# Moving the third of four sums to ScalarE and GpSimd in 14 slots of a state-space and feed-forward kernel

## The chip, the cores and the metric

The kernel runs on one core of a Trainium2 chip. Its time is the device time of one execution in microseconds; the median of three executions of the kernel before is 2763.37 us (2761.09 to 2766.05). The rows below come from a further execution, taken with the hardware profiler: 2765.08 us, with a span of 2763.3 us from the first instruction to the last.

## The reference, cut to what matters

One layer over 2048 tokens of 1024 values. A recurrent branch (2048 channels, 16 states a channel) and a feed-forward branch with 4-bit weights are computed from the same normalised input and multiplied:

```
xn = layernorm(x)
# recurrent branch, for each token t, channel d, state n
state[d, n] = state[d, n] * exp(dt[t, d] * A[d, n]) + dt[t, d] * u[t, d] * B[t, n]
y[t, d]     = sum over n of state[d, n] * C[t, n]            # the sum over the 16 states
s = ((y + u * D) * silu(gate)) @ W_out.T
# feed-forward branch
h = silu(xn @ Wg) * (xn @ Wu);  g = silu(h @ Wd + low-rank part)
out = x + s * g
```

The change touches how the sum over n is made, `y += state * C`, while the product `h @ Wd` (the down product) runs beside it.

## The kernel before, in words

After a first stage that makes projections and dt, the second stage runs 256 slots in order, s = 0 to 255. A slot is one state n of one step (`step, n = divmod(s, 16)`); a step is 512 tokens of 512 channels, held as J = 4 groups of 128 channels. Each slot does the same chain for the recurrence:

- GpSimd makes the input product `inj` for four channel groups in one instruction (L1653), into a ring of four slots. Its iteration e makes the product for slot e, once slot e - 4 has been transposed.
- ScalarE makes the four decay factors with `exp(s, j)` (L1377), into two PSUM banks in turn: each exp waits for the scan that read the bank before.
- VectorE runs four scans `scan(s, j)` (L1517), one a channel group, over 512 tokens.
- One slot later TensorE transposes the result, `turn(s, t)` for t = 0 to 3 (L1703), four 128x128 transposes each, into two PSUM banks in turn (`turned[t % 2]`, named xtp_turned in the rows). After each turn the 512 columns are multiplied by C as a per-token weight and added to `ysum[:, step % 2, t, :]`.
- The first three sums of a slot (ADDS = 3) are made by VectorE in one instruction each, `add_up(s, t)` (L1535; L1529 for n = 0). The fourth is split: ScalarE multiplies into the buffer `ev` (`weigh`, L1415), and GpSimd adds `ev` to ysum (L1665).
- Before the next turn may overwrite a bank, its reader must have finished: `turn` waits for the semaphore s_sum (VectorE's sums) or s_ev (ScalarE's products). `weigh` waits for s_acc (GpSimd's adds), since there is one `ev`.

Feed-forward work is put between these in a fixed, hand-written order, slot by slot. Slots 150 to 213 hold the down product: 16 token tiles of four slots, q = (s - 150) % 4. TensorE runs 24, 24, 24 and 14 matmuls (L1773) in q = 0, 1, 2, 3, a quarter of them behind each turn, and the low-rank product for the next tile (L1787, 43 small matmuls) at the end of q = 3. In q = 0 ScalarE and VectorE turn that into the factor `ha` (L1481, L1587). Even slots have a scaling on VectorE (L1562), odd ones the gate (L1450 on ScalarE, L1580 on VectorE). In q = 1 TensorE also transposes one group of finished ysum back (L1714), and VectorE adds the skip term (L1544); GpSimd later multiplies by the gate (L1679) and forms the low half of the result (L1684), ScalarE the high half (L1420). For n = 8 to 11 GpSimd also multiplies u by dt for the next step (L1660). All engines issue their instructions in program order, so an instruction that waits holds back everything behind it on its engine.

Of the kernel before, what the change touches and what calls it, by code (L numbers as in the profile page):

```python
# [27 lines left out]
ALU = mybir.AluOpType  # L28
ACT = mybir.ActivationFunctionType
# [3 lines left out]
L, H, DI, N, R, K, I, LR = 2048, 1024, 2048, 16, 64, 4, 2752, 32  # L33
T = 512
# [13 lines left out]
LEAD = 1  # L48
# [34 lines left out]
def mixer_kernel(nc, x, win, convw, convb, wx, wdt, bdt, alog, dskip, wout, gu_q, g_scale, u_scale,  # L83
# [3 lines left out]
    with whole:  # L87
# [47 lines left out]
        def region(base, first, shape, dt=F32):  # L135
            size = 1
            for a in shape:
                size *= a
            words = size if dt != F16 else size // 2
            view = base[:, first:first + words]  # L140
            if dt != F32:
                view = view.bitcast(dt)
            if len(shape) == 2:
                view = view.rearrange("p (a b) -> p a b", b=shape[1])
            elif len(shape) == 3:
                view = view.rearrange("p (a b c) -> p a b c", b=shape[1], c=shape[2])
            return view, first + words
# [847 lines left out]
        with ExitStack() as st:  # L995
# [33 lines left out]
            fb, at = region(xa32, 0, (2, T))  # L1029
            exd, at = region(xa32, at, (2, T))  # L1030
            fo, _ = region(xa32, 0, (FX, T))
            xo, _ = region(work, 2304, (FX, T))

            def us_of(step, j):
# [34 lines left out]
            def pieces(s):  # L1069

                m = s - FF0 + C
                if m < 0 or m > UNITS - C:
                    return (), ()
                if m == UNITS - C:
                    return (m, m + 1), (m + 2, m + 3)
                return (m,), ()

            def down_slot(s):
                return divmod(s - DOWN0, 4) if DOWN0 <= s < DOWN0 + 4 * TT else (None, None)
# [45 lines left out]
            def atleast(eng, s_, count):  # L1125
                if count > 0:
                    eng.wait_ge(s_, LEAD + count)

            with nc.Block() as block:
# [239 lines left out]
                def _(act):  # L1369
# [31 lines left out]
                    def high(k):  # L1401
# [3 lines left out]
                        atleast(act, s_hs[k % 2], k // 2 * 16)  # L1405
                        act.activation(hh[:, k % 2, 0, :], hb[:, :], ACT.Copy).then_inc(s_hi, 1)

                    def weigh(s):
                        step, n = divmod(s, N)
                        act.wait_ge(s_turn, LEAD + s * TPC + TPC)  # L1410
                        if n == 0:
                            atleast(act, s_yt, (step - 1) * J)
                        else:
                            atleast(act, s_acc, step * (N - 1) + n - 1)
                        act.activation(ysum[:, step % 2, ADDS, :] if n == 0 else ev[:, :], turned[ADDS % 2][:, :],  # L1415
                                       ACT.Copy, scale=cT[:, step // G * TPC + ADDS, n:n + 1]).then_inc(s_ev, 1)

# [9 lines left out]
                    for s in range(SLOTS):  # L1427
# [55 lines left out]
                        if ffn(k + 1):  # L1483
                            i, p = unit(k + 1)
                            act.wait_ge(s_g, LEAD + k + 2)
                            act.wait_ge(s_gsc, LEAD + 1)
                            act.activation(bank[(2 * k + 3) % 3][:, :], bank[(2 * k + 3) % 3][:, :], ACT.Copy,
                                           scale=gsc[:, 0, i:i + 1]).then_inc(s_scg, 1)
                        if s:
                            weigh(s - 1)  # L1490
                        exp(s + 1, 1)
# [16 lines left out]
                def _(v):  # L1508
# [12 lines left out]
                    def add_up(s, t):  # L1521
                        step, n = divmod(s, N)
                        dst = ysum[:, step % 2, t, :]
                        weight = cT[:, step // G * TPC + t, n:n + 1]
                        v.wait_ge(s_turn, LEAD + s * TPC + t + 1)
                        if n == 0:
                            if t == 0:
                                atleast(v, s_yt, (step - 1) * J)
                            v.tensor_scalar(dst, turned[t % 2][:, :], weight, None, ALU.mult).then_inc(s_sum, 1)  # L1529
                        else:  # L1530
                            if t < ADDS:
                                v.wait_ge(s_sum, LEAD + (s - 1) * ADDS + t + 1)
                            else:
                                v.wait_ge(s_acc, LEAD + step * (N - 1) + n - 1)
                            v.scalar_tensor_tensor(dst, turned[t % 2][:, :], weight, dst, ALU.mult, ALU.add  # L1535
                                                   ).then_inc(s_sum, 1)

# [16 lines left out]
                    for s in range(SLOTS):  # L1554
# [30 lines left out]
                        if s in HA_SLOT:  # L1585
                            v.wait_ge(d_hah, LEAD + HA_SLOT.index(s) + 1)
                            v.tensor_tensor(ha[LR:2 * LR, :], back[LR:2 * LR, 0:P], ha[LR:2 * LR, :], ALU.subtract  # L1587
                                            ).then_inc(d_hal, 1)
                        if s:
                            add_up(s - 1, 2)  # L1590
                        if ffn(k):
                            v.wait_ge(s_lu, LEAD + k + 1)
# [34 lines left out]
                def _(pool):  # L1627
# [6 lines left out]
                    for e in range(SLOTS + 6):  # L1634
                        half, odd = divmod(e + EARLY, 2)
                        if odd == 0 and EARLY <= half < 2 * DT:
                            gate_low(half, gr[:, :])
                        if e - 4 in WO_AT:
                            w = WO_AT.index(e - 4)
                            pool.wait_ge(w_hi, LEAD + w + 1)  # L1640
                            pool.tensor_tensor(wol[:, :], wor[:, :], woh[:, :], ALU.subtract).then_inc(w_lo, 1)
# [19 lines left out]
                                                   ).then_inc(s_dub, 1)  # L1661
                        step, n = divmod(e - 4, N)
                        if 0 <= e - 4 < SLOTS - 1 and n:
                            pool.wait_ge(s_ev, LEAD + e - 4 + 1)
                            pool.tensor_tensor(ysum[:, step % 2, ADDS, :], ysum[:, step % 2, ADDS, :], ev[:, :],  # L1665
                                               ALU.add).then_inc(s_acc, 1)
                        k = e - 4 - FF0
# [24 lines left out]
                def _(pe):  # L1692
                    def turn(s, t):
                        if t == 0:
                            pe.wait_ge(s_scan, LEAD + s * J + J)
                        if t == 1:
                            atleast(pe, s_ev, s)
                        elif t:
                            pe.wait_ge(s_sum, LEAD + s * ADDS + t - 1)
                        else:  # L1700
                            atleast(pe, s_sum, s * ADDS)
                        for j in range(J):
                            mm = pe.transpose(turned[t % 2][:, j * P:(j + 1) * P],  # L1703
                                              inj[:, s % RING, j, t * P:(t + 1) * P], ident[:, :])
                        mm.then_inc(s_turn, 1)

                    def y_back(step, j, dst):
                        if j == 0:
                            pe.wait_ge(s_sum, LEAD + (step + 1) * N * ADDS + (step == STEPS - 1))
                            if step < STEPS - 1:  # L1710
                                pe.wait_ge(s_acc, LEAD + (step + 1) * (N - 1))
                        atleast(pe, s_yev, step * J + j)
                        for t in range(TPC):
                            mm = pe.transpose(dst[:, t * P:(t + 1) * P], ysum[:, step % 2, t, j * P:(j + 1) * P],  # L1714
                                              ident[:, :])
                        mm.then_inc(s_yt, 1)
# [247 lines left out]
```

## Time and profile before

| | us |
|---|---|
| median of three runs (range) | 2763.37 (2761.09 to 2766.05) |
| the profiled execution | 2765.08 |
| its span | 2763.3 |
| TensorE busy | 2658.4 (96%) |
| VectorE busy | 2402.0 (87%) |
| GpSimd busy | 1982.7 (72%) |
| ScalarE busy | 1584.3 (57%) |

Busy times are the union of an engine's instruction records. They are averages over stages with different limits, so the rows further down are taken from the stretch where the down product runs, from about 1830 to 2330 us in the span. In the rows PE is TensorE, DVE is VectorE, ACT is ScalarE and POOL is GpSimd.

### The profile page before, as it was taken

How to read it: one execution, taken by the hardware profiler on the slowest of the kernel's cores; microseconds unless marked ns; L12 is line 12 of the kernel's file. 1: busy time of each engine (PE TensorE's matmuls, PEld its weight loads, DVE VectorE, ACT ScalarE, POOL GpSimd, SP SyncE). 2: the span in 40 equal slices, each digit the busy share in tenths (PEclk: the TensorE clock that was granted, in tenths of full speed). 3: DMA queues.
4: the chain of work that ended last, by engine and by line, in shares of the span. 5: the costliest groups of instructions: out<-in, count | busy, mean ns of one | idle time of the engine just before them, and what ended most of it. 6: DMA issues, size and time to landing. Idle time of an engine off the chain costs nothing.

```text
span 2763.3 us, 41632 instructions
## 1 busy us (share of the span) xinstructions
PE 2658.4 (96%) x14980; PEld 1530.1 (55%) x14980; DVE 2402.0 (87%) x2914; ACT 1584.3 (57%) x2643; POOL 1982.7 (72%) x943
## 2 busy tenths in 40 slices
PE   6999999799999999999999999989999998999999
PEld 3545555355555555555555555556666665555644
DVE  5988877699999998888888888899999999999920
ACT  4454645666666667777776776654555555445500
POOL 2311223288999988889897988788889888999811
PEclk9999999999999999999999999999999999999999
DMA  7755477255555545454544444665555658667541
GB/s 250 235 179 193 134 272 205 101 164 193 162 172 174 168 125 166 130 161 123 170 129 142 139 143 132 180 200 117 158 150 127 162 129 243 169 178 190 150 127 57
DMA packets 338797, 449.09 MB, mean 163 GB/s; under 512 B 170592, under 2 KB 181088, under 8 KB 334496
## 3 DMA queue, kind: packets, MB, share of 16 engines
q1 hardware_dynamic: 338592, 446.43, 54.8%
q8 instruction: 120, 1.97, 0.3%
q14 instruction: 85, 0.70, 0.1%
HBM read 312.39 MB, written 133.96 MB: 162 GB/s over the span
## 4 chain that ended last, share of the span: by engine, by line
PE 35%; DVE 28%; issue 11%; POOL 3%; DMA 3%; ACT 1%; DVEq 0%; SPq 0%; POOLq 0%; ACTq 0%
DVE inj L1517 15%; DVE ysum L1535 9%; PE main_bank L1745 6%; PE main_bank L1747 6%; PE xtp_turned L1703 6%; PE main_bank L1821 4%; PE misc_bank L1747 3%; PE misc_bank L1745 3%; PE misc_bank L1821 2%; DMA h_s<-work 2%; POOL inj L1653 2%; DVE work L1569 1%; DMA gs_s<-work 1%; PE main_bank L1756 1%; DVE us L1544 1%
## 5 line engine op out<-in xcount | busy, mean ns | idle before, releaser
L1653 POOL TENSOR_TENSOR inj<-dd,bb 128x2048 f32<-128x2048 f32 x255 | 1156.1, 4534 | 235.3 <-PE xtp_turned L1703 233.5
L1703 PE MATMUL xtp_turned<-ident,inj 128*128 128x128 f32 x4096 | 628.6, 277 | 45.1 <-DVE inj L1517 34.7
L1517 DVE TENSOR_TENSOR_SCAN inj<-ssm_decay,carry,inj 128x512 f32<-128x512 f32 x512 | 656.4, 1282 | 2.5 <-ACT ssm_decay L1377 2.4
L1517 DVE TENSOR_TENSOR_SCAN inj<-main_decay,carry,inj 128x512 f32<-128x512 f32 x512 | 653.6, 1277 | 0.5 <-ACT main_decay L1377 0.3
L1703 PEld LDWEIGHTS xtp_turned<-ident,inj 128*128 128x128 f32 x4096 | 504.4, 142 | 261.2 <-DVE inj L1517 91.7
L1535 DVE SCALAR_TENSOR_TENSOR ysum<-xtp_turned,cT,ysum 128x512 f32<-128x512 f32 x721 | 534.4, 741 | 99.8 <-PE xtp_turned L1703 98.6
L1377 ACT ACTIVATE main_decay<-dd,aneg 128x512 f32<-128x512 f32 x511 | 351.2, 687 | 381.4 <-DVE inj L1517 381.1
L1377 ACT ACTIVATE ssm_decay<-dd,aneg 128x512 f32<-128x512 f32 x511 | 352.6, 690 | 307.7 <-DVE inj L1517 306.3
L1745 PE MATMUL main_bank<-xx,work 128*128 128x512 f16 x936 | 356.8, 381 | 2.5 <-ACT work L1390 2.5
L1747 PE MATMUL main_bank<-xx,work 128*128 128x512 f16 x936 | 356.7, 381 | 0.0
L1665 POOL TENSOR_TENSOR ysum<-ysum,work 128x512 f32<-128x512 f32 x239 | 306.5, 1282 | 10.5 <-ACT work L1415 10.5
L1726 PE MATMUL main_bank<-xx,work 128*128 128x512 f16 x960 | 235.6, 383 | 8.8 <-PEq L278 8.8
L894 PE MATMUL main_bank<-xx,work 128*128 128x512 f16 x1008 | 226.2, 382 | 3.0 <-DMA work<-w_s 3.0
L1415 ACT ACTIVATE work<-xtp_turned,cT 128x512 f32<-128x512 f32 x239 | 162.0, 678 | 44.3 <-PE xtp_turned L1703 24.5
L1821 PE MATMUL main_bank<-xx,work 128*128 128x512 f16 x768 | 185.5, 381 | 0.0
L1747 PE MATMUL misc_bank<-xx,work 128*128 128x512 f16 x472 | 179.6, 381 | 0.0
L1745 PE MATMUL misc_bank<-xx,work 128*128 128x512 f16 x472 | 179.4, 380 | 0.0
L894 PEld LDWEIGHTS main_bank<-xx,work 128*128 128x128 f16 x1008 | 97.5, 99 | 119.0 <-issue 6.7
L821 POOL TENSOR_TENSOR taps<-halo,inj 128x12 f32<-128x12 f32 x36 | 10.0, 304 | 199.4 <-DVE halo L633 199.4
L1726 PEld LDWEIGHTS main_bank<-xx,work 128*128 128x128 f16 x960 | 94.5, 99 | 89.4 <-issue 12.9
L1747 PEld LDWEIGHTS main_bank<-xx,work 128*128 128x128 f16 x936 | 92.0, 98 | 86.3 <-issue 1.4
L1745 PEld LDWEIGHTS main_bank<-xx,work 128*128 128x128 f16 x936 | 92.0, 98 | 86.3 <-ACT work L1390 2.7
(206 smaller groups left out, 3930.3 us busy)
## 6 DMA issues: line engine op xcount, KB each, us to landing
bb<-bt_s SPq DMA_DIRECT2D x128, 512.0 KB, 6.0
work<-w_s SPq DMA_DIRECT2D x48, 512.0 KB, 3.8
work<-in_gu_q SPq DMA_DIRECT2D x88, 256.0 KB, 3.4
h_s<-work SPq DMA_DIRECT2D x88, 256.0 KB, 3.8
u_s<-inj SPq DMA_DIRECT2D x64, 256.0 KB, 4.5
dd<-dt_s SPq DMA_DIRECT2D x32, 512.0 KB, 8.8
gs_s<-work SPq DMA_DIRECT2D x64, 256.0 KB, 6.1
us<-u_s SPq DMA_DIRECT2D x60, 256.0 KB, 5.3
```

What stands on the lines that cost most here:

```text
L894: mm = pe.matmul(main[u % 3][:, :], ww[:, u % 3, part, k * P:(k + 1) * P], xx[:, c, side, k, :], start=(k == 0 and part + side == 0), stop ...
L1377: act.activation(decay[j % 2][:, :], dtb[:, step % 2, j, :], ACT.Exp, scale=aneg[:, step % G * J + j, n:n + 1]).then_inc(s_dec, 1)
L1415: act.activation(ysum[:, step % 2, ADDS, :] if n == 0 else ev[:, :], turned[ADDS % 2][:, :], ACT.Copy, scale=cT[:, step // G * TPC + ADDS, ...
L1517: v.tensor_tensor_scan(inj[:, s % RING, j, :], decay[j % 2][:, :], inj[:, s % RING, j, :], carry[:, step % G * J + j, n:n + 1], ALU.mult, ...
L1535: v.scalar_tensor_tensor(dst, turned[t % 2][:, :], weight, dst, ALU.mult, ALU.add).then_inc(s_sum, 1)
L1653: pool.tensor_tensor(inj[:, e % RING, :, :], dub[:, step % 2, :, :], bb[:, e % 8:e % 8 + 1, :].broadcast_to([P, J, T]), ALU.mult).then_inc ...
L1665: pool.tensor_tensor(ysum[:, step % 2, ADDS, :], ysum[:, step % 2, ADDS, :], ev[:, :], ALU.add).then_inc(s_acc, 1)
L1703: mm = pe.transpose(turned[t % 2][:, j * P:(j + 1) * P], inj[:, s % RING, j, t * P:(t + 1) * P], ident[:, :])
L1726: mm = pe.matmul(bank[u % 3][:, :], gw[w % 2][:, part, h * P:(h + 1) * P], xx[:, c, side, h, :], start=(h == 0 and part + side == 0), stop ...
L1745: pe.matmul(dst[:, :], w, xx[:, p, 0, h, :], start=(h == 0), stop=False, skip_group_check=True)
L1747: mm = pe.matmul(dst[:, :], w, xx[:, p, 1, h, :], start=False, stop=False, skip_group_check=True)
L1821: mm = pe.matmul(bank[z % 3][:, :], y, (wo_hi, wo_hi, wo_lo)[w][:, i, half * T:(half + 1) * T], start=(i == 0 and w == 0), stop=(i == DT - ...
```

## The change

In every slot s of the down product with s % 4 = 1, up to slot 205, the third sum (t = 2) is made as the fourth is: ScalarE multiplies the turned columns into a buffer of its own, `ev_third`, and GpSimd adds it to ysum. VectorE's `add_up(s, 2)` is left out there. Slots 153, 157, ..., 205 are meant, 14 of them. A slot's sums are made while the next slot's scans run, so the instructions move in slots 154, 158, ..., 206 (q = 0). On ScalarE the new product stands ahead of `weigh`; on GpSimd the new add is the first of iteration s + 4, ahead of that iteration's input product. The rest of the diff keeps the semaphore counts right: `sums_before`, `accs_before` and `thirds_before` count what each engine has signalled.

```diff
+            ev_third, _ = region(work, yc_at + H, (T,))
...
+            def third(s):
+                return DOWN0 <= s < DOWN0 + 4 * TT - 8 and s % 4 == 1
+            def thirds_before(s):
+                return sum(third(r) for r in range(s))
+            def sums_before(s):
+                return s * ADDS - thirds_before(s)
+            def accs_before(s):
+                return sum((r % N != 0) + third(r) for r in range(s))
...  ScalarE
+                    def weigh_third(s):
+                        step, n = divmod(s, N)
+                        act.wait_ge(s_turn, LEAD + s * TPC + ADDS)
+                        act.wait_ge(s_acc, LEAD + accs_before(s - 4) + 1)
+                        act.wait_ge(d_bl, LEAD + 1)
+                        act.activation(ev_third[:, :], turned[0][:, :], ACT.Copy,
+                                       scale=cT[:, step // G * TPC + ADDS - 1, n:n + 1]).then_inc(s_ev, 1)
...  ScalarE, in weigh(s)
-                            atleast(act, s_acc, step * (N - 1) + n - 1)
+                            atleast(act, s_acc, accs_before(s))
...  ScalarE, in the loop over slots, behind exp(s + 1, 0)
+                        if s and third(s - 1):
+                            weigh_third(s - 1)
                         if s:
                             weigh(s - 1)
                         exp(s + 1, 1)
...  VectorE, in add_up(s, t)
-                            if t < ADDS:
-                                v.wait_ge(s_sum, LEAD + (s - 1) * ADDS + t + 1)
+                            if t == ADDS - 1 and third(s - 1):
+                                v.wait_ge(s_acc, LEAD + accs_before(s - 1) + 1)
+                            elif t < ADDS:
+                                v.wait_ge(s_sum, LEAD + sums_before(s - 1) + t + 1)
...  VectorE, in the loop over slots, behind scan(s, 2)
-                        if s:
+                        if s and not third(s - 1):
                             add_up(s - 1, 2)
...  GpSimd, at the head of iteration e, ahead of the input product
+                        if third(e - 4):
+                            step = (e - 4) // N
+                            pool.wait_ge(s_ev, LEAD + e - 4 + thirds_before(e - 4) + 1)
+                            pool.wait_ge(s_sum, LEAD + sums_before(e - 4))
+                            pool.tensor_tensor(ysum[:, step % 2, ADDS - 1, :], ysum[:, step % 2, ADDS - 1, :],
+                                               ev_third[:, :], ALU.add).then_inc(s_acc, 1)
...  TensorE, in turn(s, t)
                         if t == 1:
-                            atleast(pe, s_ev, s)
+                            atleast(pe, s_ev, s + thirds_before(s))
                         elif t:
-                            pe.wait_ge(s_sum, LEAD + s * ADDS + t - 1)
+                            pe.wait_ge(s_sum, LEAD + sums_before(s) + t - 1)
+                        elif s and third(s - 1):
+                            pe.wait_ge(s_ev, LEAD + s + thirds_before(s) - 1)
                         else:
-                            atleast(pe, s_sum, s * ADDS)
+                            atleast(pe, s_sum, sums_before(s))
```

## Rows read from the trace of the kernel before

**Rows 1.** The page, section 1: busy us (share of the span) and instructions of each engine.

```profile
PE 2658.4 (96%) x14980; PEld 1530.1 (55%) x14980; DVE 2402.0 (87%) x2914; ACT 1584.3 (57%) x2643; POOL 1982.7 (72%) x943
```

**Rows 2.** Windows: stretch, length, busy us of PE, PEld, DVE, ACT, POOL, clock, DMA.

```profile
1992.50:2022.70 30.20, 29.44 (x203) 18.65 (x201) 30.14 (x35) 15.80 (x28) 27.61 (x12) 1.00 0.55 134
```

**Rows 3.** Timeline, DVE, first scans of slots 171, 172, 173: start us, us, what.

```profile
2000.26 1.26 DVE L1517 TENSOR_TENSOR_SCAN inj<-main_decay,carry,inj 128x512 f32<-128x512 f32 x1
...
2008.17 1.28 DVE L1517 TENSOR_TENSOR_SCAN inj<-main_decay,carry,inj 128x512 f32<-128x512 f32 x1
...
2015.46 1.26 DVE L1517 TENSOR_TENSOR_SCAN inj<-main_decay,carry,inj 128x512 f32<-128x512 f32 x1
```

**Rows 4.** Timeline, DVE, slot 174 (q = 0) to the next slot's first scan.

```profile
2022.73 1.26 DVE L1517 TENSOR_TENSOR_SCAN inj<-main_decay,carry,inj 128x512 f32<-128x512 f32 x1
2023.90 0.73 DVE L1535 SCALAR_TENSOR_TENSOR ysum<-xtp_turned,cT,ysum 128x512 f32<-128x512 f32 x1
2024.54 0.70 DVE L1562 TENSOR_TENSOR misc_bank<-misc_bank,work 128x512 f32<-128x512 f32 x1
2025.14 1.28 DVE L1517 TENSOR_TENSOR_SCAN inj<-ssm_decay,carry,inj 128x512 f32<-128x512 f32 x1
...
2028.29 0.28 DVE L1587 TENSOR_TENSOR work<-misc_back,work 32x128 f16<-32x128 f32 x1
2028.60 0.75 DVE L1535 SCALAR_TENSOR_TENSOR ysum<-xtp_turned,cT,ysum 128x512 f32<-128x512 f32 x1
2029.27 1.27 DVE L1517 TENSOR_TENSOR_SCAN inj<-ssm_decay,carry,inj 128x512 f32<-128x512 f32 x1
2030.46 1.26 DVE L1517 TENSOR_TENSOR_SCAN inj<-main_decay,carry,inj 128x512 f32<-128x512 f32 x1
```

**Rows 5.** Timeline, PE, slot 174 and the turn that opens slot 175.

```profile
2023.01 0.61 PE L1703 MATMUL xtp_turned<-ident,inj 128*128 128x128 f32 x4
2023.45 1.46 PE L1773 MATMUL main_bank<-xx,work 128*128 128x512 f16 x6
2024.74 0.60 PE L1703 MATMUL xtp_turned<-ident,inj 128*128 128x128 f32 x4
...
2028.86 1.46 PE L1773 MATMUL main_bank<-xx,work 128*128 128x512 f16 x6
2030.60 0.65 PE L1703 MATMUL xtp_turned<-ident,inj 128*128 128x128 f32 x4 [0.28 <-DVE inj L1517]
```

**Rows 6.** Timeline, ACT, slots 173 and 174.

```profile
2021.02 0.69 ACT L1377 ACTIVATE main_decay<-dd,aneg 128x512 f32<-128x512 f32 x1 [1.74 <-DVE inj L1517]
2021.65 0.67 ACT L1415 ACTIVATE work<-xtp_turned,cT 128x512 f32<-128x512 f32 x1
...
2028.29 0.69 ACT L1377 ACTIVATE main_decay<-dd,aneg 128x512 f32<-128x512 f32 x1 [0.95 <-DVE inj L1517]
```

**Rows 7.** Timeline, POOL, slot 174 and slots 185 and 186.

```profile
2029.11 4.53 POOL L1653 TENSOR_TENSOR inj<-dd,bb 128x2048 f32<-128x2048 f32 x1 [2.61 <-PE xtp_turned L1703]
...
2111.27 1.28 POOL L1665 TENSOR_TENSOR ysum<-ysum,work 128x512 f32<-128x512 f32 x1
2112.50 1.17 POOL L1684 TENSOR_TENSOR us<-gs,us 128x512 f16<-128x512 f32 x1
2113.61 4.56 POOL L1653 TENSOR_TENSOR inj<-dd,bb 128x2048 f32<-128x2048 f32 x1
2118.10 1.30 POOL L1665 TENSOR_TENSOR ysum<-ysum,work 128x512 f32<-128x512 f32 x1
```

**Rows 8.** Timeline, DVE, the first sum of slot 155.

```profile
1876.90 0.75 DVE L1535 SCALAR_TENSOR_TENSOR ysum<-xtp_turned,cT,ysum 128x512 f32<-128x512 f32 x1 [2.16 <-PE xtp_turned L1703]
```

**Rows 9.** Timeline, slot 153; and L1665 in 1890:2275, ns min/median/max.

```profile
1861.95 1.98 DVE L1599 SCALAR_TENSOR_TENSOR work<-work 32x1024 f16<-32x1024 f32 x1
...
1862.80 2.25 POOL L1665 TENSOR_TENSOR ysum<-ysum,work 128x512 f32<-128x512 f32 x1
...
L1665 POOL TENSOR_TENSOR ysum<-ysum,work x48: 1254/1274/1299, 1891.3 to 2266.9; 128x512 f32<-128x512 f32 x48
```

More of the change, by code:

```diff
@@ L1530, in add_up @@
                         else:
-                            if t < ADDS:
-                                v.wait_ge(s_sum, LEAD + (s - 1) * ADDS + t + 1)
+                            if t == ADDS - 1 and third(s - 1):
+                                v.wait_ge(s_acc, LEAD + accs_before(s - 1) + 1)
+                            elif t < ADDS:
+                                v.wait_ge(s_sum, LEAD + sums_before(s - 1) + t + 1)
                             else:
-                                v.wait_ge(s_acc, LEAD + step * (N - 1) + n - 1)
+                                v.wait_ge(s_acc, LEAD + accs_before(s))
                             v.scalar_tensor_tensor(dst, turned[t % 2][:, :], weight, dst, ALU.mult, ALU.add
@@ L1637, in _ @@
                             gate_low(half, gr[:, :])
+                        if third(e - 4):
+                            step = (e - 4) // N
+                            pool.wait_ge(s_ev, LEAD + e - 4 + thirds_before(e - 4) + 1)
+                            pool.wait_ge(s_sum, LEAD + sums_before(e - 4))
+                            pool.tensor_tensor(ysum[:, step % 2, ADDS - 1, :], ysum[:, step % 2, ADDS - 1, :], ev_third[:, :],
+                                               ALU.add).then_inc(s_acc, 1)
                         if e - 4 in WO_AT:
@@ L1663, in _ @@
                         if 0 <= e - 4 < SLOTS - 1 and n:
-                            pool.wait_ge(s_ev, LEAD + e - 4 + 1)
+                            pool.wait_ge(s_ev, LEAD + e - 4 + 1 + thirds_before(e - 3))
                             pool.tensor_tensor(ysum[:, step % 2, ADDS, :], ysum[:, step % 2, ADDS, :], ev[:, :],
@@ L1708, in y_back @@
                         if j == 0:
-                            pe.wait_ge(s_sum, LEAD + (step + 1) * N * ADDS + (step == STEPS - 1))
+                            pe.wait_ge(s_sum, LEAD + sums_before((step + 1) * N) + (step == STEPS - 1))
                             if step < STEPS - 1:
-                                pe.wait_ge(s_acc, LEAD + (step + 1) * (N - 1))
+                                pe.wait_ge(s_acc, LEAD + accs_before((step + 1) * N))
                         atleast(pe, s_yev, step * J + j)
```

## The prediction

> **What bounds the kernel now.** The page comes first. It shows three engines near full over the whole span, TensorE 96%, VectorE 87%, GpSimd 72% [rows 1], and so does not say which of them sets the end in the stage that changes. The next view is the sums over windows, cut at four slots of the down product: VectorE is busy 30.14 of 30.20 us, TensorE 29.44, GpSimd 27.61, ScalarE 15.80, at the full granted clock [rows 2]. The reader should see that VectorE alone has no room and that TensorE has 0.76 us in four slots.
>
> Then VectorE's own timeline. A slot begins with the first of its four scans, and I call the slots by their place q in a token tile's four: q = 0 holds the product with ha, q = 1 the transpose back, and q = 3 ends with the low-rank product. First scans stand at 2000.26, 2008.17, 2015.46 and 2022.73, the next at 2030.46 [rows 3, 4]: the slots last 7.91 (q=1), 7.29 (q=2), 7.27 (q=3) and 7.73 us (q=0), 30.20 together. Within the q=0 slot each instruction starts before the one ahead has ended in the records (a scan of 1.28 us, the next start 1.17 to 1.19 us on), so start to start is the cost of one, not its duration: a scan 1.17 to 1.19, a sum 0.64 (2023.90 to 2024.54), the scaling 0.60, the third sum 0.67 (2028.60 to 2029.27) [rows 4]. None of these rows shows VectorE waiting for another engine: it is the bound of this stage, from slot 158 to 213, where the same four lengths repeat.
>
> **The change part by part.** A "third" slot s has s % 4 = 1, from 153 to 205: 14 of them. Its sums are made one slot later, so the saving is in slots 154, 158, ..., 206, all q=0.
>
> *Removed from VectorE:* one 512-wide sum in each of these. After the scan and the 0.28 us subtraction for ha, the fourth scan can follow at once: its factors came from ScalarE a scan earlier. Value 0.67 us each [rows 4], between 0.64 (what the other sums take) and 0.75 (its own duration); the q=0 slot becomes 7.73 - 0.67 = 7.06 us. Thirteen of the slots (158 to 206) lie in the regular stretch: 13 x 0.67 = 8.7 us. The first, slot 154, I cost at nothing: in the slot behind it VectorE's first sum waits 2.16 us for TensorE [rows 8], and TensorE there comes from work for ha that the removed sum does not precede, so 0.67 us less in front only lengthens that wait. If that is wrong it gives 0.67 us more.
>
> *Added to ScalarE:* one Copy with a scale from PSUM, the form that starts at 2021.65; start to start it costs between 0.63 (2021.02 to 2021.65) and its full 0.69 [rows 6], and I take 0.63. It stands behind the exp that starts 5.56 us into the slot (2028.29 - 2022.73), so it runs from 6.19 to 6.88, the old Copy from 6.82, and the exp for the next slot's second scan follows at about 7.45 to 8.15. That scan is due at 7.06 + 1.17 + 0.64 = 8.87 [rows 4]: hidden, with 0.7 us over. ScalarE at 15.80 of 30.20 us has room for the rest [rows 2].
>
> *TensorE:* the next slot's first turn now waits for ScalarE's Copy (6.88) in place of VectorE's sum. TensorE's own work in the slot runs from 2023.01 to 2030.15 (the last six matmuls start at 2028.86, and six take 1.29 start to start, 2023.45 to 2024.74), 7.14 us; today it then waits 0.28 us for the scan, until 0.14 behind the first scan's start [rows 4, 5]. Afterwards it would be allowed at 7.06 + 0.14 = 7.20 and is free at 7.42 into the slot. So TensorE is late by 0.22 us and its idle goes; its four transposes end 0.60 us on, at 8.02, and the sum that reads them is due at 7.06 + 1.17 = 8.23. Hidden by 0.2 us. The next slot's work is that of this one and four transposes (0.44, 2023.01 to 2023.45), at most 7.6 us of 7.91, so it is caught up before q=2. This cover is thin: if TensorE took 0.3 us longer, the saving would shrink one for one.
>
> *Added to GpSimd:* an add of 512 columns, 1.23 us start to start (2111.27 to 2112.50), placed ahead of the state product (4.49 us, 2113.61 to 2118.10) of iteration e [rows 7], behind which stand the old add, on some iterations the product with dt, and the gate's product or subtraction. It waits for ScalarE's Copy, so it starts at about 6.95 and the product at 8.18, where today it starts at 6.38 (2029.11 - 2022.73) [rows 4, 7]. That product is needed three slots on. GpSimd has 2.59 us free in these four slots [rows 2], 1.23 + 0.67 of which goes. In an ordinary tile the old add then starts at 12.67 and ends at 13.94, 6.9 us into q=1, and ScalarE's Copy there waits less than half a microsecond for it; the exp behind it ends before 8.6 and is due at 7.91 + 2.41 = 10.3 (2.41 from 2022.73 to 2025.14, with the scaling in it). From there GpSimd catches up. Cost nothing. The other new waits are met long before: VectorE's third sum of the next slot waits for the new add, done at 8.2, and is due 4.8 us into q=1, at 11.9; GpSimd's own wait for VectorE is for sums of the slot before, and ScalarE's for an add of a tile ago.
>
> Once in 16 slots four dt products (1.23 each) come in a row. Worked on with the same paces from a q=0 slot: state product at 8.18, dt 12.67, old add 13.90, its end 15.17, which is 8.1 into q=1; the next chain ends 7.1 into q=2, the next 8.0 into q=3 (with gate product 1.23 and subtraction 1.11, 2112.50 to 2113.61, between [rows 7]), and the one behind it 7.6 into the next q=0 slot. ScalarE's Copy, 0.05 us behind each of these, then the exp 0.63 later and 0.69 long: in the first three cases the exp is done 0.8, 0.6 and 0.15 us before its scan is due; in the last it ends at 8.98 and should be done by about 8.76. Loss 0.2 us. Such groups (iterations 168 to 171, 184 to 187, 200 to 203) are three: 0.6 us. Bounds: nothing, if the paces are 0.05 better, and 1.3 us each (the whole add late), 3.9 us.
>
> *The path that VectorE and GpSimd share.* The trace shows one GpSimd add of 2.25 us instead of 1.27, begun 0.85 us behind a VectorE instruction of 1.98 us on SBUF operands; but 48 adds of the regular stretch, beside a VectorE that is never idle, took 1254 to 1299 ns [rows 9]. By these rows the new add costs VectorE nothing. The Trainium skill (Perfetto Trace Analysis, "Optimizing Scalar/DVE Operations") warns that moving work between the two "might not help", for they share a read port of SBUF, and its page SBUF — State Buffer ("Summary: rules for kernel authors") says that where VectorE has two SBUF inputs the one that issues second is fully blocked. The trace agrees in the one long add; its scans and sums, with one input from PSUM, show no such block. By the rows the term is nothing; by the rule, if it held for scans, it is the slower rival below.
>
> *Sum.* 8.7 - 0.6 = 8.1 us. The profiled execution took 2765.08 us around its span of 2763.3, and becomes 2757.0; it lay 1.7 us over the median of three, 2763.37, so the forecast for a median is 2755.3 us. Bounds: 14 x 0.67 = 9.4 us gained at best, 2754.0; 8.7 - 3.9 = 4.8 us at the worst of the GpSimd term, 2758.6. Medians of such runs (2761.09 to 2766.05 in three) add some 1.5 us to each side: 2752.3 to 2760.
>
> **Rivals.**
> *TensorE takes over.* For it: only 0.76 us of its time in four slots is free, the saving takes 0.67, and idle of 0.28 in one slot cannot serve another. Against: the cover of 0.2 us just worked out, and slots q=2 and q=3 with waits left. If the turns were 0.35 us longer where they follow without a wait, half the saving is lost: 13 x 0.33 = 4.3 us gained, 2759.1.
>
> *ScalarE and GpSimd chain at its bound.* The same place as my 0.6 us, but with the whole add late in each of three groups: 4.8 us gained, 2758.6. For it: with 1.23 more GpSimd is at 28.84 of 29.53 us in the tile of [rows 2], and a tile with all four dt products is over its time. Against: the slack of the three slots before.
>
> *Slower: the new add holds up VectorE.* It runs from 6.95 to 8.2 us, beside the first scan of q=1, and on a full VectorE every delay counts. If that scan waited out the whole add, each of the 14 slots would lose 1.28 us for 0.67 gained: 14 x 0.61 = 8.5 us slower, 2771.9. It decides from 0.67 us of delay per add on. For it: one pair of instructions in this trace that did hold each other up [rows 9]. Against: there VectorE was the one that did not wait, and in the rows of slot 174 its scans keep their 1.28 us while GpSimd's product runs. The skill's rule on two SBUF inputs, named above, would allow it only if a scan counted as such an instruction.
>
> *Nothing.* The edges of slots (0.06 us before ha, the wait for ha's Copy on ScalarE) swallow it: 2763. Little speaks for this: no engine but VectorE is full in [rows 2].
>
> **How the numbers follow.** Two medians of this kernel that differ by less than 0.2%, 5.5 us, can't be told from no change. Forecast 2755.3 (own range 2752.5 to 2757.8): 0.66, with a gain over 5.5 us nearly always (0.62). GpSimd chain 0.11, TensorE 0.11: each with a gain near 4.5 us, over the line one time in three (0.07 in all, 0.15 within). Nothing 0.05, within. Slower 0.07, of which 0.06 is past the line. So faster 0.69, same 0.25, slower 0.06. The range takes in the two middle cases, leaves the slower one out, and runs from 2752 to 2762.
>
> **What would show it.** In the changed profile: q=0 slots from 158 to 206 of 7.06 us between first scans and the other three lengths as they were; VectorE 34 instructions in a tile without idle; ha's subtraction followed at once by a scan; TensorE's idle of 0.28 at the start of q=1 gone; 14 more Copies and adds, the latter 1.27 us long; the state product 1.8 us later in q=0; in slots 171, 187 and 203 a second scan that waits 0.2 us for its exp. I am wrong if q=1 slots grow (the exp or TensorE), if sums in them wait for turns, or if GpSimd's adds take over 1.3 us.

## The result and the profile after

The changed kernel took 2756.25 us (median of 19 runs, 2752.93 to 2762.37), the kernel before 2763.76 us beside it (median of 19). The ratio is 0.9975, interval 0.9968 to 0.9982: 6.9 us faster, between 5.0 and 8.8. (The two medians as they stand differ by 7.5 us, which lies inside that interval.) The forecast was 8.1 us and 2755.3.

The page's first section (columns as in [rows 1]) shows 14 instructions fewer on VectorE and 14 more on ScalarE and GpSimd:

```profile
PE 2653.1 (96%) x14980; PEld 1529.7 (55%) x14980; DVE 2392.3 (87%) x2900; ACT 1587.5 (58%) x2657; POOL 1999.2 (73%) x957
```

In the windows view, four slots of the down product (171 to 174) are 29.60 us instead of 30.20. ([rows 2] is cut at slots 170 to 173, which hold one of each q as well; 171 to 174 were 30.20 us before too, with TensorE busy for 29.44.) VectorE is still full, TensorE now has 0.40 us left:

```profile
1999.20:2028.80 29.60, 29.20 (x201) 18.73 (x199) 29.54 (x35) 16.30 (x30) 27.07 (x13) 1.00 0.57 148
```

VectorE's timeline of slot 174, to be read against [rows 4]. Ahead of the scan at 2027.60 there is now only the subtraction for ha; the slot lasts from 2021.73 to 2028.80, 7.07 us for 7.73:

```profile
2021.73 1.26 DVE L1543 TENSOR_TENSOR_SCAN inj<-main_decay,carry,inj 128x512 f32<-128x512 f32 x1
...
2027.29 0.28 DVE L1615 TENSOR_TENSOR work<-misc_back,work 32x128 f16<-32x128 f32 x1
2027.60 1.28 DVE L1543 TENSOR_TENSOR_SCAN inj<-ssm_decay,carry,inj 128x512 f32<-128x512 f32 x1
2028.80 1.26 DVE L1543 TENSOR_TENSOR_SCAN inj<-main_decay,carry,inj 128x512 f32<-128x512 f32 x1
2029.97 0.73 DVE L1563 SCALAR_TENSOR_TENSOR ysum<-xtp_turned,cT,ysum 128x512 f32<-128x512 f32 x1
```

TensorE in the same slot, against [rows 5]. Its last six matmuls begin at 2027.86 and the turn behind them at 2029.15 follows without idle, 0.35 us into the next slot and no longer 0.14. It ends at 2029.75, and the sum that reads it starts at 2029.97, when VectorE comes to it: nothing is lost, 0.2 us is left.

```profile
2022.01 0.61 PE L1739 MATMUL xtp_turned<-ident,inj 128*128 128x128 f32 x4
...
2027.86 1.46 PE L1809 MATMUL main_bank<-xx,work 128*128 128x512 f16 x6
2029.15 0.60 PE L1739 MATMUL xtp_turned<-ident,inj 128*128 128x128 f32 x4
```

ScalarE, against [rows 6]: exp, the new Copy, the old Copy, exp, each 0.57 to 0.63 us behind the one ahead.

```profile
2027.29 0.69 ACT L1393 ACTIVATE main_decay<-dd,aneg 128x512 f32<-128x512 f32 x1 [0.94 <-DVE inj L1543]
2027.92 0.67 ACT L1429 ACTIVATE work<-xtp_turned,cT 128x512 f32<-128x512 f32 x1
2028.49 0.68 ACT L1439 ACTIVATE work<-xtp_turned,cT 128x512 f32<-128x512 f32 x1
2029.06 0.69 ACT L1393 ACTIVATE ssm_decay<-dd,aneg 128x512 f32<-128x512 f32 x1
```

GpSimd, against [rows 7]: the new add starts 6.93 us into the slot (6.95 was forecast), the state product at 8.16 (8.18).

```profile
2028.66 1.27 POOL L1670 TENSOR_TENSOR ysum<-ysum,work 128x512 f32<-128x512 f32 x1 [2.53 <-ACT work L1429]
2029.89 4.54 POOL L1687 TENSOR_TENSOR inj<-dd,bb 128x2048 f32<-128x2048 f32 x1
2034.37 1.29 POOL L1699 TENSOR_TENSOR ysum<-ysum,work 128x512 f32<-128x512 f32 x1
```

All 14 new adds take what such adds took before [rows 9] (the line of the source view, ns min/median/max):

```profile
L1670 POOL TENSOR_TENSOR ysum<-ysum,work x14: 1262/1270/1274, 1874.2 to 2265.2; 128x512 f32<-128x512 f32 x14
```

The whole regular stretch is best measured by the first scans of slots 157 and 214 in VectorE's timeline. In the kernel before:

```profile
1894.64 1.26 DVE L1517 TENSOR_TENSOR_SCAN inj<-main_decay,carry,inj 128x512 f32<-128x512 f32 x1
...
2324.79 1.26 DVE L1517 TENSOR_TENSOR_SCAN inj<-main_decay,carry,inj 128x512 f32<-128x512 f32 x1
```

In the changed one:

```profile
1896.18 1.26 DVE L1543 TENSOR_TENSOR_SCAN inj<-main_decay,carry,inj 128x512 f32<-128x512 f32 x1
...
2318.01 1.26 DVE L1543 TENSOR_TENSOR_SCAN inj<-main_decay,carry,inj 128x512 f32<-128x512 f32 x1
```

430.15 us became 421.83: 8.32 us saved, 13 slots of 7.07 or 7.08 us. (In each kernel below this distance is called the stretch. It repeats to 0.05 us between executions, where whole times vary by some microseconds, so it tells kernels apart that the times cannot.) Outside the stretch the profile shows two more things. Slot 154 is 0.66 us shorter and the slots behind it give that back, and slot 216, which is not part of the change, is 0.90 us longer; both are taken up below. The profiled executions as wholes differ by less than the stretch, 2765.08 and 2759.21 us, because the changed kernel came to slot 154 already 1.54 us later (1866.70 for 1865.16); the second profiles below came to it at 1863.39 and 1862.09, so the way there differs by some microseconds from execution to execution.

### The profile page after: what moved, and what is told of

The parts are those of the page before. It is cut to its first block, busy times and chain, and to the rows that moved or that the text cites. A ratio compares the mean times of both kernels' runs of the same rounds, so it can differ in the third digit from the quotient of the medians.

```text
span 2757.4 us, 41660 instructions
## 1 busy us (share of the span) xinstructions
PE 2653.1 (96%) x14980; PEld 1529.7 (55%) x14980; DVE 2392.3 (87%) x2900; ACT 1587.5 (58%) x2657; POOL 1999.2 (73%) x957
## 4 chain that ended last, share of the span: by engine, by line
PE 34%; DVE 28%; issue 10%; DMA 3%; POOL 3%; ACT 1%; SPq 0%; DVEq 0%; POOLq 0%; ACTq 0%
DVE inj L1543 15%; DVE ysum L1563 9%; PE main_bank L1781 6%; PE main_bank L1783 6%; PE xtp_turned L1739 6%; PE main_bank L1857 4%; PE misc_bank L1781 3%; PE misc_bank L1783 3%; DMA h_s<-work 3%; PE misc_bank L1857 2%; POOL inj L1687 2%; DVE work L1597 1%; DMA gs_s<-work 1%; PE main_bank L1792 1%; DVE us L1572 1%
## 5 line engine op out<-in xcount | busy, mean ns | idle before, releaser
L1563 DVE SCALAR_TENSOR_TENSOR ysum<-xtp_turned,cT,ysum 128x512 f32<-128x512 f32 x707 | 522.6, 739 | 97.8 <-PE xtp_turned L1739 97.1
```

## The experiments

Times are medians beside runs of the kernel before on the same chip; ratios are to that kernel.

**The added work alone.** VectorE keeps its sum, ScalarE and GpSimd do the new work as well.

```diff
-                        if s and not third(s - 1):
+                        if s:
                             add_up(s - 1, 2)
...
+                        act.wait_ge(s_sum, LEAD + sums_before(s) + ADDS)
...
-                            pool.tensor_tensor(ysum[:, step % 2, ADDS - 1, :], ysum[:, step % 2, ADDS - 1, :], ev_third[:, :],
+                            pool.tensor_tensor(ev_third[:, :], ev_third[:, :], ev_third[:, :],
```

> This kernel adds the work of the change to ScalarE and GpSimd and takes nothing from VectorE: in the same 14 slots VectorE makes its third sum as before, ScalarE then also copies the turned columns into the extra buffer (behind VectorE's sum, so some 0.45 us later than in the change), and GpSimd doubles that buffer in place, ahead of the state product. The output is that of the kernel before. Theory (the added work is hidden, only a group of four dt products lets 0.1 us through): the kernel before plus 0 to 0.5 us, q=0 slots of 7.73 us, no idle of VectorE. Rival (the new GpSimd add holds up VectorE, or the exp queued behind the new Copy comes late): over 1 us per slot, 5 us or more over the kernel before, with q=1 slots over 7.91 us.

2764.07 us, ratio 1.0001 (0.9992 to 1.0009); the stretch is 430.16 us, as before. VectorE's slot 174, from 2021.74 to 2029.47, is again 7.73 us, sum and all:

```profile
2021.74 1.27 DVE L1544 TENSOR_TENSOR_SCAN inj<-main_decay,carry,inj 128x512 f32<-128x512 f32 x1
...
2027.30 0.28 DVE L1614 TENSOR_TENSOR work<-misc_back,work 32x128 f16<-32x128 f32 x1
2027.61 0.75 DVE L1562 SCALAR_TENSOR_TENSOR ysum<-xtp_turned,cT,ysum 128x512 f32<-128x512 f32 x1
2028.28 1.27 DVE L1544 TENSOR_TENSOR_SCAN inj<-ssm_decay,carry,inj 128x512 f32<-128x512 f32 x1
2029.47 1.26 DVE L1544 TENSOR_TENSOR_SCAN inj<-main_decay,carry,inj 128x512 f32<-128x512 f32 x1
```

GpSimd's new instruction in the next row runs beside the first scan of slot 175, which keeps its 1.26 us. So the add does not hold VectorE up, and the slower rival falls. (It takes one operand twice and lasts 1.04 us, not 1.27, so the test is a little milder than the change; the 14 adds of the change itself, above, complete it.)

```profile
2029.21 1.04 POOL L1669 TENSOR_TENSOR work<-work 128x512 f32<-128x512 f32 x1 [3.70 <-ACT work L1430]
```

**The removal alone.** VectorE's third sum is left out in the 14 slots, nothing takes its place, and its terms are missing from the output.

```diff
-                        if s and third(s - 1):
-                            weigh_third(s - 1)
...
-                        if third(e - 4):
-                            ...
-                            pool.tensor_tensor(ysum[:, step % 2, ADDS - 1, :], ...)
```

> This kernel leaves VectorE's third sum out in the 14 slots and puts nothing in its place (those terms are missing from the output). It shows what the removal alone can give. Theory: 13 x 0.65 = 8.5 us faster than the kernel before, the same as the change within 0.5 us; q=0 slots of 7.07 us, and slots 171, 187 and 203 (q=1, after a group of dt products) back from 8.00 to 7.91 us. Rival (the added work costs something in each slot of the change, which the removal outweighs): 2 us or more faster than the change.

2756.15 us, ratio 0.9975 (0.9965 to 0.9985), the change's own ratio. The stretch is 421.60 us: 8.55 less than before, 13 x 0.66. The change's 421.83 differs by 0.23 us, and it lies in slots 171, 187 and 203 (8.00, 7.99 and 8.00 us for 7.91 here, each rounded). That is the price of the work added.

```profile
1893.47 1.26 DVE L1541 TENSOR_TENSOR_SCAN inj<-main_decay,carry,inj 128x512 f32<-128x512 f32 x1
...
2315.07 1.27 DVE L1541 TENSOR_TENSOR_SCAN inj<-main_decay,carry,inj 128x512 f32<-128x512 f32 x1
```

**How thin TensorE's cover is.** In each of the 14 slots TensorE makes the last turn's four transposes twice; once on the change, once on the kernel before.

```diff
-                        for j in range(J):
+                        for j in tuple(range(J)) * (2 if t == ADDS and third(s) else 1):
                             mm = pe.transpose(turned[t % 2][:, j * P:(j + 1) * P], ...)
```

> The change, and in each of its 14 slots TensorE makes the four transposes of the last turn twice, 0.44 us more work for it, with the same result. It measures how thin TensorE's cover is. Theory (TensorE has 0.15 to 0.2 us left in a q=0 slot after the change): it comes to the next slot's first turn 0.80 us into q=1 in place of 0.35, the first sum waits about 0.3 us, q=1 slots grow from 7.91 to 8.2, and the kernel is 13 x 0.3 = 4 us slower than the change. Rival (TensorE has room enough): as fast as the change, q=1 slots of 7.91.

> The kernel before with the same doubled transposes in the same 14 slots, 0.44 us more TensorE work in each. Theory: there TensorE has 0.28 us idle at the start of q=1 and 0.3 us until a sum would wait, so the kernel is as fast as before within 1 us, slots of 7.73 and 7.91 us. Rival (any TensorE work in this stage costs time, since it is 97% busy): 13 x 0.44 = 5.7 us slower.

On the change: 2759.12 us, ratio 0.9981 (0.9973 to 0.9990), the stretch 425.20 us, 3.37 more. q=1 slots are 8.19 us. TensorE's and VectorE's timelines, at the end of slot 174: the eight transposes at 2025.06, the next turn only at 2027.23, 0.80 us into the slot that began at 2026.43, and a sum that waits 0.18 us for it (and starts 1.44 us behind the scan, for 1.17 without a wait).

```profile
2025.06 1.04 PE L1739 MATMUL xtp_turned<-ident,inj 128*128 128x128 f32 x8
2025.93 1.46 PE L1809 MATMUL main_bank<-xx,work 128*128 128x512 f16 x6
2027.23 0.60 PE L1739 MATMUL xtp_turned<-ident,inj 128*128 128x128 f32 x4
```

```profile
2026.43 1.26 DVE L1543 TENSOR_TENSOR_SCAN inj<-main_decay,carry,inj 128x512 f32<-128x512 f32 x1
2027.87 0.75 DVE L1563 SCALAR_TENSOR_TENSOR ysum<-xtp_turned,cT,ysum 128x512 f32<-128x512 f32 x1 [0.18 <-PE xtp_turned L1739]
```

On the kernel before the same transposes cost nothing: 2762.91 us, ratio 0.9998 (0.9990 to 1.0007), the stretch 430.14. The next turn starts at 2028.23, right when the scan allows it, though TensorE has just done 0.44 us more:

```profile
2026.05 1.04 PE L1703 MATMUL xtp_turned<-ident,inj 128*128 128x128 f32 x8
2026.92 1.46 PE L1773 MATMUL main_bank<-xx,work 128*128 128x512 f16 x6
2028.23 0.66 PE L1703 MATMUL xtp_turned<-ident,inj 128*128 128x128 f32 x4
```

So the change used up most of TensorE's room in these slots: what cost nothing before it costs 0.26 us a slot after it (3.37 us in 13).

**The same move in q=3.** As much work moved per slot, where TensorE has hardly any room. (In this and the later kernels that move other sums, ScalarE's new Copy waits for the add of the moved sum before it, since there is one `ev_third`.)

```diff
-                return DOWN0 <= s < DOWN0 + 4 * TT - 8 and s % 4 == 1
+                return DOWN0 <= s < DOWN0 + 4 * TT - 8 and s % 4 == 0 and s % N != 0 and s > 153
```

> The same move of the third sum, but from the q=3 slots (those that end with the low-rank product) in place of the q=0 ones: s % 4 = 0, but for n = 0, 10 slots. VectorE, ScalarE and GpSimd do as much as in the change per slot moved; only TensorE's room differs, for in q=3 it has none left: it comes to the next first turn 0.28 us into q=0 already before. Theory (the saving lasts as far as TensorE's room goes): q=3 slots fall from 7.27 to 6.6 us, the first sum of q=0 waits 0.45 us, q=0 slots grow to 8.2, and 10 x 0.2 = 2 us are left of 6.6. Rival (VectorE alone sets the time): 6.6 us faster than the kernel before, as the change is per slot.

2762.9 us, ratio 1.0004 (0.9996 to 1.0013), the stretch 428.22, 1.93 us saved of 6.6. VectorE, slots 173 and 174: the q=3 slot is 6.61 us (2014.67 to 2021.28), and then the first sum, due at 2022.45, comes at 2022.86 behind a turn that TensorE ended late.

```profile
2014.67 1.26 DVE L1545 TENSOR_TENSOR_SCAN inj<-main_decay,carry,inj 128x512 f32<-128x512 f32 x1
...
2021.28 1.26 DVE L1545 TENSOR_TENSOR_SCAN inj<-main_decay,carry,inj 128x512 f32<-128x512 f32 x1
2022.86 0.75 DVE L1565 SCALAR_TENSOR_TENSOR ysum<-xtp_turned,cT,ysum 128x512 f32<-128x512 f32 x1 [0.32 <-PE xtp_turned L1741]
```

Of 0.66 us per move 0.43 is handed back one slot later, so TensorE's room in q=3 was 0.23 us; slots 171, 187 and 203 take 0.12 us each besides. Slots 214 and 216 are 0.14 and 1.08 us longer here, and the 0.7 us that would be left is too small to be seen in the time (the interval of the ratio runs from 1.1 us faster to 3.6 slower). This is the rival "TensorE takes over", in the place where it is true.

**Two moves in four slots.** q=0 and q=2 (`s % 4 in (1, 3) and s > 151`).

> The change, and the same move in the q=2 slots as well (s % 4 = 1 and 3): 12 more in the regular stretch, two in four slots. Theory (GpSimd comes to its bound in the groups of four dt products, TensorE nearly everywhere): in ordinary tiles 1.1 to 1.3 us saved of 30.2, but in each of the three groups GpSimd is 1.3 us and more later than in the change, ScalarE's Copy waits for it and scans wait for their exp, 2 us lost per group; in all 0 to 3 us faster than the change. Rival (GpSimd has room): 12 x 0.65 = 7.8 us faster than the change.

2755.64 us, ratio 0.9978 (0.9969 to 0.9988); the stretch 423.49, 1.7 us longer than the change's. Ordinary tiles gain 1.3 us as they should. The profile has 27 of the new Copies, and 25 of the shortened slots lie in the stretch (the text put on record for the second buffer counts 26 sums). Of 25 x 0.66 = 16.5 us each of the three groups of dt products hands back 3.1 (0.6, 0.6, 1.5 and 0.35 us in slots 167, 169, 170 and 171), and slot 157 0.53; 6.66 are left. In slot 170 the second scan waits 1.45 us for its exp, and the waits of the whole stretch name the chain: ScalarE's Copy for GpSimd's add, VectorE's scan for ScalarE's exp (us, times, longest).

```profile
1999.64 1.28 DVE L1545 TENSOR_TENSOR_SCAN inj<-ssm_decay,carry,inj 128x512 f32<-128x512 f32 x1 [1.45 <-ACT ssm_decay L1393]
```

```profile
ACT work L1441 <- POOL ysum L1701: 38.2, 26, 3.7
...
DVE inj L1545 <- ACT ssm_decay L1393: 8.1, 12, 1.4
```

**Fewer moves around the groups.** First without the move for n = 7 (`and s % N != 7`), then without those for n = 3 and n = 7.

> As the kernel with moves in q=0 and q=2, but the move whose add would stand among a group of four dt products (n = 7) is left out: 9 more moves than the change. Theory (the groups are where GpSimd loses it): 9 x 0.65 = 5.9 us faster than the change, less some 0.1 us a tile for TensorE, about 5 us: 2751 us, and no scan that waits over 0.2 us for an exp. Rival (TensorE's work of 29.1 us a tile is the bound, not GpSimd): 2 us or less faster than the change.

> One buffer, moves in q=0 and q=2 but for n = 3 and n = 7, whose adds stand ahead of or in a group of dt products: 6 more moves than the change in the regular stretch. Theory (GpSimd's backlog in a group is made by the adds just ahead of it): slots 167 and 171 back at 7.91 and 8.00 us, the stretch at 421.8 - 6 x 0.65 = 417.9 us, the kernel near 2752 us. Rival (TensorE's room is used up): 420 us or more for the stretch.

Without n = 7: 2754.62 us, ratio 0.9973 (0.9962 to 0.9983), the stretch 419.73, 2.1 us less than the change's where I had expected about 5: q=1 slots 167, 183 and 199 are 0.6 us longer, slot 170 and its like 0.25 and slot 171 and its like 0.35, and six scans wait for an exp, up to 0.5 us. The theory missed that the add for n = 3, just ahead of a group, hurts too. Without both: 2750.1 us (median of five), ratio 0.9947 (0.9934 to 0.9959), the stretch 418.46 for 417.9 expected, slot 167 back at 7.91 and slot 171 at 8.01. The 0.53 us over the forecast are those of slot 157 again, where VectorE waits 0.4 us for a turn.

**A second buffer for ScalarE's fourth product.** Moves in q=0 and q=2, all of them.

```diff
+            ev_odd, _ = region(work, yc_at + H + T, (T,))
+            def odd(s):
+                return DOWN0 + 5 <= s < DOWN0 + 4 * TT - 8 and s % 2 == 1
...
-                            atleast(act, s_acc, accs_before(s))
+                            last = [r for r in range(s) if r % N and odd(r) == odd(s)]
+                            if last:
+                                act.wait_ge(s_acc, LEAD + accs_before(last[-1] + 1))
```

> Both moves (q=0 and q=2, 26 sums) and a second buffer for ScalarE's fourth product, used by odd slots from 155 to 205, so that ScalarE no longer waits for the GpSimd add of the slot before but for that of two slots before. Theory (what the groups of dt products cost is ScalarE's Copy, and the exp behind it, waiting for that add; GpSimd itself still fits): no scan waits for an exp, the stretch from slot 157 to 214 falls from 421.8 us in the change to 414 to 416, the kernel to about 2749 us. Rival (GpSimd's own work in a group, or TensorE's, is the bound, whatever ScalarE waits for): no better than the kernel with one buffer, 423.5 us for the stretch and 2755 us.

2750.06 us (median of five), ratio 0.9944 (0.9930 to 0.9957), the shortest stretch of all, 417.30, though not as short as the 414 to 416 expected; its time is that of the kernel above with fewer moves. (Lines not shown make GpSimd's add read the right buffer and wait for the adds before it.) With the same moves and one buffer the stretch was 423.49, so ScalarE's wait for GpSimd was two thirds of what the groups cost, 6.2 of 9.3 us. No scan waits for an exp any more. What stays is the next wait of the same kind: ScalarE's Copy for the gated output waits for GpSimd's gate product, and VectorE's gate (L1619) then waits 0.92 us for the tanh behind it, once per group.

```profile
ACT us L1455 <- POOL gs L1726: 5.2, 6, 1.4
...
DVE xa L1619 <- ACT xa L1485: 2.7, 3, 0.9
```

> The second buffer, and moves in q=0 and q=2 but for n = 7: 9 more moves than the change in the regular stretch. In the kernel with all moves and two buffers VectorE waits 0.92 us in slots 169, 185 and 201 for ScalarE, which had waited for GpSimd's gate product. Theory (GpSimd's backlog makes that wait too, and one move less in the group takes it away): no wait of VectorE over 0.1 us from slot 158 to 213, the stretch at 421.6 - 9 x 0.655 = 415.7 us against 417.3, the kernel 1 to 2 us faster than with all moves if slot 216 stays as short. Rival (the wait stays and the moves left out are lost besides): 419 us for the stretch.

With the second buffer and without n = 7: 2752.07 us, ratio 0.9952 (0.9937 to 0.9967), the stretch 417.41 for 415.7 expected. The wait shrank and did not go, and three moves were lost for it, so it came out even:

```profile
1986.37 0.69 DVE L1619 SCALAR_TENSOR_TENSOR xa<-xa,misc_bank 128x512 f32<-128x512 f32 x1 [0.26 <-ACT xa L1485]
```

**Second profiles of both kernels**, for slot 216.

> The change itself once more, for a second profile of it. In the first, slot 216 (where the output product begins, right behind the down product) was 8.11 us long against 7.20 before, TensorE's clock being at half there. Theory (where the clock's low stretch falls differs from execution to execution): in a second profile that slot may be anywhere from 7.2 to 8.3 us. Rival (the change itself brings it): 8.0 us or more again. Slots 158 to 213 sum up as before within 0.2 us either way.

> The kernel before once more, for a second profile of it, for the same question: slot 216 anywhere from 7.2 to 8.3 us if the place of the clock's low stretch is a matter of the execution, 7.2 again if not. From slot 157 to 214: 430.15 us within 0.2.

One execution each. The change once more: 2755.87 us, the stretch 421.88, slot 216 8.06 us. The kernel before once more: 2760.52 us, the stretch 430.16, slot 216 7.20. So the theory that slot 216 differs from execution to execution has nothing for it; see below.

## Why the prediction was right

**VectorE is the bound of the stage: right.** Removing its instruction alone gives all of the gain, adding all the rest alone costs nothing that can be seen (430.16 for 430.15 us in the stretch).

**13 x 0.67 = 8.7 us: right, 8.55 measured** (13 x 0.66). The start-to-start distance of [rows 4] was the right price; the instruction's own duration of 0.75 us would have given 9.8.

**Slot 154 at nothing: right.** VectorE's first wait in slot 155 is 2.82 us where it was 2.16 [rows 8], longer by the 0.66 saved ahead of it. A second wait in that slot is 0.35 us longer and slot 156 0.35 shorter, so that from the first scan of slot 154 to that of slot 157 both kernels take 29.48 us. These slots are not as steady as the stretch: the change took 29.49 us again in its second profile, but the kernel before took 28.01, with the granted clock at 1.00 where it was 0.94 in the other three. Equal clocks are compared here; the difference between clocks, 1.5 us, is more than twice what slot 154 could have given. The two waits in the changed kernel:

```profile
1878.45 0.75 DVE L1563 SCALAR_TENSOR_TENSOR ysum<-xtp_turned,cT,ysum 128x512 f32<-128x512 f32 x1 [2.82 <-PE xtp_turned L1739]
...
1885.46 0.75 DVE L1563 SCALAR_TENSOR_TENSOR ysum<-xtp_turned,cT,ysum 128x512 f32<-128x512 f32 x1 [1.73 <-PE xtp_turned L1739]
```

**TensorE, hidden by 0.2 us: right.** Forecast: the turn 0.36 us into q=1, measured 0.35. The padded kernel shows that the cover was that thin: 0.44 us more gave 0.26 per slot.

**The groups of dt products, 0.2 us each: right in mechanism and place, too large in size.** Measured 0.09, 0.08 and 0.09 by slots, 0.23 in all by the stretch, for 0.6. ScalarE's Copy in slot 171 waits 0.80 us for GpSimd, the exp behind it starts at 2000.34, and the scan 0.03 us behind its end:

```profile
1999.76 0.69 ACT L1439 ACTIVATE work<-xtp_turned,cT 128x512 f32<-128x512 f32 x1 [0.80 <-POOL ysum L1699]
2000.34 0.69 ACT L1393 ACTIVATE ssm_decay<-dd,aneg 128x512 f32<-128x512 f32 x1
```

```profile
2000.35 0.73 DVE L1563 SCALAR_TENSOR_TENSOR ysum<-xtp_turned,cT,ysum 128x512 f32<-128x512 f32 x1
2001.06 1.28 DVE L1543 TENSOR_TENSOR_SCAN inj<-ssm_decay,carry,inj 128x512 f32<-128x512 f32 x1
```

GpSimd was as late as forecast: this Copy starts 7.66 us into the q=0 slot, where 7.6 and 0.05 were forecast. But I had put the Copy and the exp 0.63 us apart, and they come at 0.58 (1999.76 to 2000.34); and I had wanted the exp done 0.11 us before its scan (8.76 for 8.87 us), where 0.03 was enough. The two make up the difference of 0.13 us a group.

**GpSimd's add and VectorE: no block,** as the rows of before had it. The Trainium skill (Perfetto Trace Analysis, "Optimizing Scalar/DVE Operations") warns that moving work between the two might not help. Here it helped: 14 adds of 1.26 to 1.27 us beside a full VectorE, and a scan of 1.26 us beside one.

**What I had not in the sum: slot 216, 0.9 us.** The stretch gained 8.32 us where 8.1 were forecast, and 0.90 went again in the first slot of the output product. TensorE comes to it from two slots in which it is busy for only 2.57 of 7.27 and 5.29 of 8.06 us (3.67 and 5.28 before), at a mean granted clock of 0.95 and 0.50 (0.63 and 0.69 before). In the windows view (clock in the column behind the busy times) the 8 us from that slot's start are at 0.56 and 1.00 in the kernel before, and one sum waits for a turn, 0.27 us:

```profile
2340.10:2344.00 3.90, 3.90 (x15) 2.02 (x14) 3.63 (x5) 1.71 (x4) 3.90 (x3) 0.56 1.05 388
2344.00:2348.00 4.00, 4.00 (x24) 2.37 (x23) 3.98 (x5) 1.49 (x3) 2.26 (x3) 1.00 1.05 386
```

```profile
2343.51 0.75 DVE L1535 SCALAR_TENSOR_TENSOR ysum<-xtp_turned,cT,ysum 128x512 f32<-128x512 f32 x1 [0.27 <-PE xtp_turned L1703]
```

and in the changed kernel at 0.50 and 0.89, with two sums that wait 0.95 and 0.24 us for turns:

```profile
2333.30:2337.20 3.90, 3.90 (x15) 2.17 (x14) 3.15 (x4) 1.73 (x4) 3.90 (x3) 0.50 1.05 387
2337.20:2341.40 4.20, 4.20 (x23) 2.39 (x22) 3.75 (x4) 0.77 (x2) 1.45 (x3) 0.89 1.05 387
```

```profile
2337.41 0.75 DVE L1563 SCALAR_TENSOR_TENSOR ysum<-xtp_turned,cT,ysum 128x512 f32<-128x512 f32 x1 [0.95 <-PE xtp_turned L1739]
...
2339.59 0.75 DVE L1563 SCALAR_TENSOR_TENSOR ysum<-xtp_turned,cT,ysum 128x512 f32<-128x512 f32 x1 [0.24 <-PE xtp_turned L1739]
```

8.32 - 0.90 = 7.4 us, which is within the interval of the ratio (5.0 to 8.8) and near what the two medians differ by (7.5). The loss is not made good behind the slot: from the first scan of slot 214 to the end of the span the kernel before takes 438.51 us and the changed one 439.39. The slot was 7.20 to 7.24 us in both profiles of the kernel before, with the added work alone, with the padding on the kernel before and with the second buffer (7.30 in that without n = 7); it was 8.11 and 8.06 in the two profiles of the change, 8.21 with the removal alone, 7.81 with two moves, and 7.99 to 8.33 in four others. It therefore belongs neither to the moved work (the removal alone has it, the second buffer with 27 moves has not) nor to a single execution.

Its length goes with the granted clock in it. In the slot's first 6 us the mean granted clock was 0.72 to 0.77 in the six profiles with a slot of 7.30 us or less, and 0.56 to 0.65 in the eight with 7.81 or more. In the changed kernel the clock is at half all through slot 215 and for 4.8 us of slot 216; in the kernel before it is back at full for some 3 us at the end of slot 215 and then at half for 3.4 us of slot 216. What fixes where it falls no run here shows, and that stays open. The place of the slot in the span alone does not: with the padding on the kernel before it began at 2337.74 us and took 7.23, with the move in q=3 it began at 2338.10 and took 8.29. The prediction has no term for the clock, having looked at it in the stretch, where it is full throughout; what was missing is to ask at what clock the slots behind the stretch run.

The range, the sign and the order of the terms held. That 8.1 us came so close to 8.32 owes something to luck: the removed sums gave 0.15 us less than forecast and the groups took 0.37 less, and the 0.9 us of slot 216 were in no term. The rivals did not come true in the change, but two of them came true one step further: TensorE in q=3, the ScalarE and GpSimd chain with two moves.

## What to carry to other kernels

Where one engine is full in every slot and issues without a gap, an instruction taken from it is worth its start-to-start distance, and only in slots where the next engine has that much room: take the room slot by slot, not as a busy share of the stage (TensorE was 97% busy, and yet the 0.66 us came through whole in q=0 with 0.2 to spare, and only 0.23 of it in q=3). Work moved to a half-idle engine that issues in program order costs through what is queued behind it; add it where no burst follows, or give the waiting writer a second buffer first, as that alone turned 423.5 us into 417.3; leaving out the moves around the bursts gave nearly as much, 418.5. Where a kernel's whole time varies by microseconds, the distance between two marked instructions told effects of 0.1 us apart.

## What was not expected of the hardware

A GpSimd add of 512 columns that reads one buffer twice and writes it took 1.04 us, against 1.27 us with two different inputs. And the clock beside the changed stage: a slot that the change does not touch was 0.9 us longer in both profiles of the changed kernel than in both of the kernel before, at a lower granted clock (0.60 and 0.61 for 0.72 in its first 6 us), and slots 154 to 156 of one and the same kernel took 29.48 us at a mean granted clock of 0.94 and 28.01 at 1.00.
